# A merged-weight feed-forward on eight cores: GpSimd's columns of W2 from 256 to 288, TensorE's stripes from 48 to 46 a chunk, and the order of the images turned round with every chunk

## What was changed

`W2_BY_TENSOR` goes from 256 to 224 columns: from chunk 1 on TensorE merges 14 stripes of W2 instead of 16, the last unit of a chunk has 6 of them, and GpSimd, ScalarE and VectorE work on 288 columns instead of 256. Chunk 0 is still merged by TensorE alone, in 64 stripes. The images are gone through backwards in the even chunks 0 to 12 and forwards otherwise, so the last image of each of the chunks 0 to 12 is the first of the next; its outputs stay in the PSUM banks, the next chunk's are accumulated on them, and VectorE's two additions between are left out. In the last chunk the root and the gain of image 1 come ahead of the relu and the low part of image 3.

```diff
@@ -28,7 +28,7 @@
 LN_EPS = 1e-5
 LN_MERGE = 0.03
 HEADS, HD = 8, 64
...
-W2_BY_TENSOR = 2*P
+W2_BY_TENSOR = 14*16
...
@@ -1146,11 +1146,30 @@
 
             return min(2 * ADDS * (CHUNKS - 1), 2 * ADDS * c + AHEAD + 2 * ADDS * (b + 1) // B)
 
+        def image(c, b):
+
+            return B - 1 - b if c % 2 == 0 and c < CHUNKS - 2 else b
+
+        def stays(c, b):
+
+            return b == B - 1 and c < CHUNKS - 3
+
+        def adds_until(turn):
+
+            return 2 * (turn - min(turn // B, CHUNKS - 3))
+
+        def last_added(c, b):
+
+            for turn in range(B * c + b - 1, -1, -1):
+                if image(turn // B, turn % B) == image(c, b) and not stays(turn // B, turn % B):
+                    return turn
+            return None
+
         def next_image(c, b):
             return (c, b + 1) if b + 1 < B else (c + 1, 0)
 
         def in_bank(c, k):
-            return ps[:, merge_bank(c, k), :].rearrange("p (b f) -> p b f", b=B)
+            return ps[:, merge_bank(c, k), :].rearrange("p (b f) -> p b f", b=B)[:, :, 0:len(stripes(c, k)) * STRIPE]
 
...
@@ -1254,7 +1274,7 @@
                     n = 0
                     for wk, xk in PARTS:
                         for dc in range(DC):
-                            m = pe.matmul(ps[:, hidden_bank(b), 0:SE], w1[c % 2][:, wk, dc, b, :], x2[b][:, xk, dc, :],
+                            m = pe.matmul(ps[:, hidden_bank(b), 0:SE], w1[c % 2][:, wk, dc, m_b, :], x2[m_b][:, xk, dc, :],
                                           start=(n == 0), stop=(n == 3 * DC - 1))
                             n += 1
                     m.then_inc(ff1_mm, 1)
@@ -1265,18 +1285,20 @@
                         pe.wait_ge(pool_low, B * (c - 1) + b + 1)
                     pe.wait_ge(hid_low, B * c + b + 1)
                     for u in range(2):
-                        if 2 * (B * c + b) + u >= 2:
-
-                            pe.wait_ge(added, 2 * (B * c + b) + u - 1)
+                        if c + b and not (b == 0 and stays(c - 1, B - 1)):
+
+                            pe.wait_ge(added, adds_until(B * c + b - 1) + u + 1)
                         for k in range(2):
                             dc = 2 * u + k
                             if c == 0:
 
                                 for n in range(2):
-                                    pe.matmul(ps[:, 4 + dc, 0:SE], ident_r[:], x2[b][:, n, dc, :], start=(n == 0), stop=False)
+                                    pe.matmul(ps[:, 4 + dc, 0:SE], ident_r[:], x2[image(c, b)][:, n, dc, :], start=(n == 0), stop=False)
                             for n, (wk, hk) in enumerate(PARTS):
-                                m = pe.matmul(ps[:, 4 + dc, 0:SE], w2[c % 2][:, wk, b, dc * P:(dc + 1) * P],
-                                              hid[:, (B * c + b) % HIDDEN_SLOTS, hk, :], start=(n == 0 and c > 0), stop=(n == 2))
+                                m = pe.matmul(ps[:, 4 + dc, 0:SE], w2[c % 2][:, wk, image(c, b), dc * P:(dc + 1) * P],
+                                              hid[:, (B * c + b) % HIDDEN_SLOTS, hk, :],
+                                              start=(n == 0 and c > 0 and not (b == 0 and stays(c - 1, B - 1))),
+                                              stop=(n == 2 and not stays(c, b)))
                         m.then_inc(ff2_mm, 1)
 
                 def output_rows(b):
@@ -1286,14 +1308,14 @@
                     pe.wait_ge(pool_low, B * (c - 1) + b + 1)
                     pe.wait_ge(hid_low, B * c + b + 1)
 
-                    pe.wait_ge(added, 2 * (B * (c - 1) + b) + 2)
+                    pe.wait_ge(added, adds_until(B * (c - 1) + b + 1))
                     slot = (B * c + b) % HIDDEN_SLOTS
                     for t, (at, n) in enumerate(TILES):
                         if b == 0 and t == 2:
 
-                            pe.wait_ge(added, 2 * (B * c - 1) + 1)
+                            pe.wait_ge(added, adds_until(B * c - 1) + 1)
                         if b == 1 and t == 0:
-                            pe.wait_ge(added, 2 * B * c)
+                            pe.wait_ge(added, adds_until(B * c))
                         if b == 2:
 
...
@@ -1365,8 +1387,9 @@
                     act.wait_ge(pooled, pool_steps(c, b))
                     if c >= 2:
 
-                        act.wait_ge(ff2_mm, 2 * (B * (c - 2) + b) + 2)
-                    nc.scalar.copy(w2[c % 2][:, 0, b, W2_D:], sums[c % 2][:, b]).then_inc(pool_high, 1)
+                        at = [image(c - 2, n) for n in range(B)].index(image(c, b))
+                        act.wait_ge(ff2_mm, 2 * (B * (c - 2) + at) + 2)
+                    nc.scalar.copy(w2[c % 2][:, 0, image(c, b), W2_D:], sums[c % 2][:, b]).then_inc(pool_high, 1)
...
+                                             scale=pool_gates[:, image(tc, 2 * pair + k), e:e + 1]).then_inc(product_made, 1)
...
@@ -1418,6 +1441,8 @@
                         for k in BEFORE[b] if more else ():
                             high_part(c + 1, k)
                         make_products(before + rest * 3 // 7)
+                        if not more and b == 2:
+                            root_of_variance(1)
                         if more or b + 1 < B:
                             relu(*next_image(c, b))
                         make_products(before + rest * 4 // 7)
@@ -1431,7 +1456,6 @@
                         if not more and b == 1:
                             root_of_variance(0)
                             normalise_rows(0)
-                root_of_variance(1)
                 scale_rows(1)
                 root_of_variance(2)
                 scale_rows(2)
@@ -1488,8 +1512,9 @@
                     if c:
                         dve.wait_ge(base_ld[c % 2], 16 * ((c + 1) // 2))
                     dve.wait_ge(merge_mm, first_unit(c) + k + 1)
-                    shared = base[c % 2][:, k // DC, k % DC * P:(k % DC + 1) * P]
-                    dve.tensor_tensor(in_bank(c, k), in_bank(c, k), shared.unsqueeze(1).to_broadcast([P, B, P]),
+                    width = len(stripes(c, k)) * STRIPE
+                    shared = base[c % 2][:, k // DC, k % DC * P:k % DC * P + width]
+                    dve.tensor_tensor(in_bank(c, k), in_bank(c, k), shared.unsqueeze(1).to_broadcast([P, B, width]),
                                       ALU.add).then_inc(based, 1)
 
...
@@ -1506,11 +1531,12 @@
                 def add_outputs(c, b, u):
                     turn = B * c + b
                     dve.wait_ge(ff2_mm, 2 * turn + u + 1)
-                    if c:
-
-                        dve.wait_ge(added, 2 * (turn - B) + u + 1)
-
-                    before = acc[:, b, 2 * u:2 * u + 2, :] if c else \
+                    b, last = image(c, b), last_added(c, b)
+                    if last is not None:
+
+                        dve.wait_ge(added, adds_until(last) + u + 1)
+
+                    before = acc[:, b, 2 * u:2 * u + 2, :] if last is not None else \
                         biases[:, b, CHUNKS + 2 * u:CHUNKS + 2 * u + 2].unsqueeze(2).to_broadcast([P, 2, S])
                     dve.tensor_tensor(acc[:, b, 2 * u:2 * u + 2, :], ps[:, output_banks(u), 0:S], before,
                                       ALU.add).then_inc(added, 1)
...
+                        dve.scalar_tensor_tensor(total, tv_pool[c % 2][:, e], pool_gates[:, image(c, b), e:e + 1],
                                                  total if e else base[c % 2][:, 1, W2_D:], ALU.mult, ALU.add).then_inc(begun, 1)
...
                 def pool_low_part(c, b):
                     dve.wait_ge(pool_high, B * (c - 1) + b + 1)
-                    dve.tensor_tensor(w2[c % 2][:, 1, b, W2_D:], sums[c % 2][:, b],
-                                      w2[c % 2][:, 0, b, W2_D:].bitcast(F32), ALU.subtract).then_inc(pool_low, 1)
+                    dve.tensor_tensor(w2[c % 2][:, 1, image(c, b), W2_D:], sums[c % 2][:, b],
+                                      w2[c % 2][:, 0, image(c, b), W2_D:].bitcast(F32), ALU.subtract).then_inc(pool_low, 1)
...
@@ -1593,7 +1619,7 @@
                     for b in range(B):
                         if (c or b) and (more or b == 0):
                             before = (c, b - 1) if b else (c - 1, B - 1)
-                            for u in range(added_early(*before), 2):
+                            for u in range(added_early(*before), 0 if stays(*before) else 2):
                                 add_outputs(*before, u)
@@ -1602,6 +1628,9 @@
                             begin_sum(*sum_of)
                         for k in BEFORE[b] if more else ():
                             low_part(c + 1, k)
+                        if not more and b == 2:
+                            invert(1)
+                            multiply_gain(1)
                         if more or b + 1 < B:
                             low_hidden(*next_image(c, b))
                         for k in AFTER[b] if more else ():
@@ -1613,9 +1642,6 @@
                         if not more:
```

(14 more changed lines are left out.)

## The program it belongs to

```python
g = (jnp.einsum('bsh,eh->bse', gh, gfc2_w) + gfc2_b).mean(axis=1)
W1m = W1 + jnp.einsum('be,efd->bfd', g, tv_W1)
b1m = b1 + g @ tv_b1
W2m = W2 + jnp.einsum('be,edf->bdf', g, tv_W2)
b2m = b2 + g @ tv_b2
...
h = jax.nn.relu(jnp.einsum('bsd,bfd->bsf', x, W1m) + b1m[:, None, :])
out = jnp.einsum('bsf,bdf->bsd', h, W2m) + b2m[:, None, :]
res = x + out
mu = res.mean(axis=-1, keepdims=True)
var = res.var(axis=-1, keepdims=True)
return (res - mu) * jax.lax.rsqrt(var + LN_EPS) * lng + lnb
```

## Baseline

| | before |
|---|---|
| median of 3 runs | 692.53 us (691.84 to 693.02) |
| profiled execution, its own time | 691.62 us |
| span of the page's core in it | 689.1 us (cores 684.1 to 689.5) |
| PE / PEld busy | 658.8 / 592.4 us |
| DVE / ACT / POOL busy | 499.7 / 443.0 / 375.0 us |
| mean granted clock by core | 0.973 to 0.978 |

### Profiler output for the unedited kernel

The page is one execution under the profiler, slowest core; times in us unless marked ns, Lnnn a source line. Parts: engine busy times, 40 slices in busy tenths (PEclk is TensorE's granted clock), DMA queues, the critical chain, the costliest instruction groups (busy, mean ns, idle before and its releaser), DMA issues. The chain is left out here.

```text
span 689.1 us, 12980 instructions; the slowest of 8 cores (684.1 to 689.5 us)
## 1 busy us (share of the span) xinstructions
PE 658.8 (96%) x4655; PEld 592.4 (86%) x4655; DVE 499.7 (73%) x911; ACT 443.0 (64%) x1060; POOL 375.0 (54%) x306
## 2 busy tenths in 40 slices
PE   7989999999999899998999999999999999999993
PEld 4777777777867778798999999999999999999992
DVE  3888584376366454265789889988998899888767
ACT  3468632871476373147777978797879787878742
POOL 1534190324042222028578787877787778877616
PEclk9998999999999799999999999999999999999997
DMA  8800004001200360368755675468546755675124
GB/s 261 261 1 1 1 1 142 1 1 33 74 1 2 100 207 22 110 200 297 240 170 170 219 261 189 163 214 262 199 161 206 263 172 184 209 262 148 56 66 130
DMA packets 25216, 97.52 MB, mean 142 GB/s; under 512 B 3250, under 2 KB 3378, under 8 KB 21826
## 3 DMA queue, kind: packets, MB, share of 16 engines
q1 hardware_dynamic: 25122, 96.67, 42.6%
q10 hardware_dynamic: 32, 0.03, 0.1%
HBM read 89.98 MB, written 6.72 MB: 140 GB/s over the span
## 5 line engine op out<-in xcount | busy, mean ns | idle before, releaser
L1452 POOL TENSOR_TENSOR sums<-sums,products 128x512 f32<-128x512 f32 x210 | 273.7, 1330 | 104.0 <-ACT products L1400 94.7
L1400 ACT ACTIVATE products<-tv_pool,pool_gates 128x256 f32<-128x256 f32 x420 | 187.5, 505 | 0.9 <-DMA tv_pool<-tv_W_pool 0.6
L1244 PE MATMUL ps<-gates,tv 128*128 128x64 f32 x1536 | 182.1, 272 | 2.4 <-DMA tv<-tv_W 2.4
L1244 PEld LDWEIGHTS ps<-gates,tv 128*128 128x128 f32 x1536 | 180.9, 192 | 3.3 <-DMA tv<-tv_W 2.6
L1345 ACT CAST w<-ps 128x512 fp32r<-128x512 f32 x98 | 57.4, 586 | 94.6 <-DVE ps L1492 92.5
L1278 PE MATMUL ps<-hid,w 128*128 128x274 f32 x720 | 106.0, 293 | 0.0
L1278 PEld LDWEIGHTS ps<-hid,w 128*128 128x128 f32 x720 | 96.0, 190 | 0.0
L1497 DVE TENSOR_TENSOR w<-ps,w 128x512 fp32r<-128x512 f32 x98 | 67.3, 686 | 25.0 <-ACT w L1345 24.1
L1515 DVE TENSOR_TENSOR acc<-ps,acc 128x546 f32<-128x546 f32 x112 | 77.8, 714 | 0.1
L1492 DVE TENSOR_TENSOR ps<-ps,base 128x512 f32<-128x512 f32 x98 | 67.3, 688 | 8.2 <-PE ps L1244 8.0
L1531 DVE SCALAR_TENSOR_TENSOR sums<-tv_pool,pool_gates,base 128x256 f32<-128x256 f32 x60 | 60.7, 1048 | 3.0 <-DMA base<-shared_W 3.0
(11 more groups left out here) (174 smaller groups left out, 925.9 us busy)
## 6 DMA issues: line engine op xcount, KB each, us to landing
tv<-tv_W SPq DMA_DIRECT2D x90, 512.0 KB, 7.5
tv_pool<-tv_W_pool SPq DMA_DIRECT2D x16, 1024.0 KB, 6.8
base<-shared_W SPq DMA_DIRECT2D x16, 512.0 KB, 6.1
x_scratch<-xT SPq DMA_DIRECT2D x2, 1096.0 KB, 6.6
x<-x_scratch SPq DMA_DIRECT2D x2, 1096.0 KB, 13.9
v<-w_qkv SPq DMA_DIRECT2D x2, 1024.0 KB, 15.5
tv<-tv_W SPq DMA_DIRECT2D x1, 2048.0 KB, 11.7
raw_patches<-x SPq DMA_DIRECT2D x3, 588.0 KB
```

Of the source, the lines that this page charges most:

```text
L1244: m = pe.matmul(in_bank(c, k)[:, :, n * STRIPE:(n + 1) * STRIPE], lhs, gates[:], start=True, stop=True)
L1400: nc.scalar.activation(products[:, n // 2 % PRODUCTS, k], tv_pool[tc % 2][:, e], ACT.Copy, scale=pool_gates[:, 2 * pair + k, e:e + 1]).the ...
L1452: nc.gpsimd.tensor_tensor(total, total, products[:, m % PRODUCTS], ALU.add).then_inc(pooled, 1)
```

## Forecast, written ahead of the run

TensorE alone was taken to bound the merging stretch; -7.1 us for stripes, +0.6 at the start and -1.0 in the tail gave -7.5 us, so 685.0 us, range 683.3 to 688.8.

## Timing with the edit

Change in run time: +0.94%.

The changed kernel takes 699.39 us (median of 4 runs, 698.39 to 709.98; the highest had one die at a lower clock and is not in the ratio), against 692.18 us before: 1.0094 times the time, 95% interval 1.0079 to 1.011, slower by about 6.5 us by this ratio.

What follows compares the result with a forecast made beforehand.

Steps and rivals of the forecast that it cites:

- TensorE alone sets the pace: Merging stretch: TensorE busy for all 25.5 us, so work taken from it shortens a chunk while others stay below its period.
- In the 25.5 us ..., one chunk long.: Merging stretch from 445.5: one chunk taken as 25.5 us, with VectorE busy 22.59, ScalarE 19.51 and GpSimd 20.42.
- new period of 25.0 us: Chunks with fewer stripes on TensorE: the length becomes about 25.0 us, which no other engine's work was to reach.
- GpSimd's forecast 21.0 us: GpSimd's 14 additions a chunk: each grows by proportion from 1.334 to 1.50 us, 21.0 us a chunk.
- ScalarE's 22 us: ScalarE's work in a chunk: 28 products of 505 ns grow by at most an eighth, 1.8 us, to some 22 us.
- VectorE about 22 us, off the path.: VectorE's work in a chunk: additions saved, some paid back in wider sums, about 22 us, below the 25.0 us period.
- wider sums: VectorE's sums in a chunk: their extra width pays back some of the time saved by additions left out; no separate size.
- The additions left out: VectorE at 13 chunk changes: two 0.714 us additions fewer in each, 18.6 us in all, off the path.
- 30 stripes are 7.1 us: TensorE's merging in 15 chunks: 2 stripes fewer in each, 0.238 us a stripe, 7.1 us saved, all on the path.
- The start, +0.6 us for a longer transfer: Start, where TensorE waited 2.65 us for a transfer behind the pooled weights: these grow by an eighth, adding about 0.6 us.
- The tail, -1.0 us: Tail: image 1's earlier root and gain let VectorE's next statistics start as the rows arrive, 1.0 us off.
- The strongest way to slower: ScalarE's products, held back by slower GpSimd, delay casts feeding TensorE: 0.7 us in each of 15 chunks, 10.5 us, 695.5 us.

## Looking back

### Why the prediction was wrong

685.0 us was forecast, 7.5 less than before, and the kernel came out 6.5 us slower. The main cause: beside GpSimd's additions of 576 instead of 512 elements two of VectorE's instructions take longer, and the loop through VectorE and ScalarE, which had just fitted into TensorE's 22.92 us a chunk (mean of ten chunks on eight cores), takes 23.54 us. With the additions alone put back to 512 elements, so that the other 32 columns of each sum are left without seven experts, the chunk was 22.71 us and the kernel 0.4% faster than before. That run also takes work from GpSimd; but with all the work done and nothing changed but each addition made in two halves, GpSimd was busy for 129.18 of 130 us instead of 113.31, and yet the chunk was 23.11 us and the kernel as fast as before (0.9995). So what costs in the changed kernel is first the length of GpSimd's single instruction, and not its load.

**"TensorE alone sets the pace", and less work on it shortens a chunk as long as the busy times of the others stay below the period.** The first half was right: TensorE was busy for 25.50 of 25.50 us. The second is the step that failed. The ceiling was taken from busy times, but VectorE and ScalarE wait for each other (VectorE adds the shared weight, ScalarE takes the high part, VectorE the low part, with products and sums in the same two orders), so their loop is longer than either one's work. In the changed kernel VectorE is busy for 19.9 us and ScalarE for 19.3 of a chunk of 23.54 (109.76 and 106.64 of 130 us), neither is full, and yet the chain of waits of the slowest core runs through these two, and from 380 to 640 us never through TensorE. That the loop had almost no room was to be read before: the low part behind VectorE's two sums, 2.29 us, ended only 0.40 us before TensorE began the unit that needs it. With sums of 2.80 us TensorE waits 0.74 us there, once a chunk. With that low part put ahead of the two sums this wait went, others came at the output banks, and the chunk was 23.15 us: the order of VectorE's instructions is part of the loss and not all of it.

**"In the 25.5 us ..., one chunk long."** A chunk is 22.93 us, from one of its transfers to the next; 25.5 was the length of the window. The shares were right, but the load of the others was then set against a new period of 25.0 us instead of 22.5. GpSimd's forecast 21.0 us is 93% of that, not 84%, and the forecast 22 us for each of the other two would have left hardly anything. ScalarE's 22 us was itself too high: 19.51 and 1.8 are 21.3, and its 28 products grew by 27 ns each, 0.8 us in all, not 1.8.

**"VectorE about 22 us, off the path."** Its busy time was 20.1 us of a chunk before and 19.9 after (113.83 of 130 us at 22.93 a chunk, 109.76 at 23.54): the two additions left out gave 1.43 us and the narrower last unit about 0.26 (two instructions of 0.56 instead of 0.69 us), and longer instructions took nearly all of it back. Between 380 and 640 us the mean sum went from 1125 to 1356 ns and the low part of the pooled weight (the 288 columns made without TensorE) from 480 to 676, four of each a chunk, (231 + 196) x 4 = 1.7 us. The prediction had some of this as "wider sums", by width alone. Little of it is VectorE's own work: the sum of 256 columns took 0.47 us before GpSimd had begun, and beside it up to GpSimd's median addition plus a quarter of a microsecond: 1520 ns by 1297 before, 1696 by 1430 in the changed kernel, 1062 by 802 with the additions in halves. With the additions back at 512 elements and the sum still at 288 columns it was 1549 by 1293. VectorE's low part of a merging unit, with one operand in PSUM, did not grow: 664 to 665 ns in the mean beside GpSimd instructions of 0.86, 1.35 and 1.50 us in the mean (additions in halves, at 512 and at 576 elements). The Trainium skill, "SBUF — State Buffer", section "Who interferes with whom", says that a VectorE instruction with two SBUF inputs contends with a GpSimd instruction that reads SBUF, and the page says that the shared pair of ports is held for a whole instruction. The traces agree in these four pairs of lengths and in the instruction with one operand in PSUM that did not grow; the ports themselves are in no trace.

**The additions left out.** VectorE's two additions fewer a chunk were called off the path. That holds for 256 columns: with the turned order alone the kernel took 0.9996 (0.9979 to 1.0013) of the time before. It does not for 288: without them, and without the turned order that makes them possible, the wider split was not 0.9% but 3.2% slower, with chunks of 24.56 us. The two together hid 1.0 us of damage a chunk; they were not run apart.

**"30 stripes are 7.1 us", what TensorE no longer merges.** The mechanism is real, the size was too large. The busy time of a group over its count gave 0.238 us a stripe; where TensorE set the pace with 46 stripes, with GpSimd's additions put back to 512 elements, two stripes less made the chunk 0.21 us shorter with 0.16 us of waits left in it (1.8 us in 260, nearly all ahead of weight loads), about 0.19 us a stripe if these are counted, and a merging unit of 8 stripes starts 1.70 us ahead of what follows it, 0.21 each. 30 stripes are about 6 us at the most, by this estimate.

**The start, +0.6 us for a longer transfer.** The first four chunks became 2.2 us longer, and it is the widening that does it: with the split alone put back they took 96.26 us against 96.34 before. With GpSimd's additions alone back at 512 elements they still took 97.88. TensorE's wait at this place grew in all cores: before, four cores waited 2.0 to 2.65 us for the transfer and four 1.8 us for a low part; in the changed kernel four waited 3.0 to 3.8 us for the transfer, 1.1 more in the mean where 0.6 was forecast, and four 2.1 us for the low part. How the rest of the 2.2 us comes about was not followed.

**The tail, -1.0 us.** The root and the gain of image 1, moved ahead, did what was forecast: the last gain comes 1.05 us sooner after the first output rows (20.17 to 19.12 us). But all of it was given back within the last 10 us, +1.03, and so it was with the split put back (20.17 to 19.13 us, then +0.95). GpSimd's additions of the residual, of the image before the last, did not come sooner with it. Their last ends 4.36 us after the last gain begins, from 3.27 before, VectorE's last product 4.30 us after it both times; and the three stores of VectorE's products are issued behind the stores of GpSimd's sums, now 1.09 us later. Before (core 6, last gain at 680.93), then changed (core 3, at 687.73):

```profile
680.50 3.71 POOL L1464 TENSOR_TENSOR tv<-tv 98x512 f32<-98x512 f32 x3
...
684.57 1.21 SPq L1221 DMA_DIRECT2D out<-products  x3
```
```profile
688.38 3.71 POOL L1488 TENSOR_TENSOR tv<-tv 98x512 f32<-98x512 f32 x3
...
692.46 1.39 SPq L1240 DMA_DIRECT2D out<-products  x3
```

The chain of waits of the changed kernel ends with

```profile
by line: POOL h L1488 29.1%; POOL tv L1488 17.5%; POOLq L1187 8.7%; issue 6.3%
```

where before it ended with VectorE's last products. The prediction followed VectorE and not the engine that takes over from it.

**The strongest way to slower, 695.5 us,** had the right sign of trouble, a TensorE that waits about 0.7 us a chunk, but by another mechanism: ScalarE held back by a slower GpSimd. ScalarE waited 0.4 us for GpSimd in all of 300 to 640 us. And the chance given to slower, 0.06, was far too small for a kernel whose other three engines were 77 to 89% busy in the stretch.

**What stays open.** That VectorE's instructions wait for the port, and not for something else that a running GpSimd instruction does, is argued from the lengths and from which instructions grow, not shown by a kernel in which the sum's operand is elsewhere; that was not tried. Of the 1.1 us of a chunk between what was forecast (22.93 less 0.47) and what came, 0.83 went with GpSimd's longer addition, and 0.20 with ScalarE's longer products when these alone were put back (1.0073 of the time before); how the two add up was not run. With the shorter products GpSimd's own additions came into the chain of waits (41.5 of the 260 us from 380 to 640), which they were not in the changed kernel. The low part ahead of the sums was not combined with the halved additions.

### What to carry to other kernels

Before work is moved off a full engine, measure the length of one turn from a mark that comes once in it, and follow the longest loop that does not touch the full engine: here two engines at 84% and 82% that hand each other small pieces had no room at all. Look also at which instructions share the time with the one that is made longer: here VectorE's sum with both operands in SBUF took as long as the GpSimd addition beside it and up to 0.27 us more, so GpSimd's wider additions were paid on VectorE, and in halves they made the kernel 1% faster though GpSimd was busier. When a tail is shortened on one engine, look at which engine ends second, and at what its stores hold up.

### What the runs showed of the hardware

Making GpSimd's additions of 576 elements as two of 288 raised its busy time for them from 1.47 to 1.64 us (228.7 us for 156, 259.6 for 317 halves) and cut VectorE's sum from 1356 to 853 ns, while its low part of the pooled weight grew from 676 to 790 ns. GpSimd was idle for 0.82 of 130 us then, so there was hardly a moment in which that low part found it idle; that this is why it grew is argued, not shown. And in the kernel with the wider split alone, where TensorE waited 13.7 us in 260, the granted clock was 0.97 over 430 to 560 us, against 1.00 in all the others. Two chunks at 1.00 took 24.55 and 24.57 us, as most at 0.93 to 0.99 did; in one at 0.93, of 25.84 us, TensorE was busy throughout.
